# First layer norm: the second tile of each group normalised on VectorE instead of ScalarE

## What was changed

Of each group ScalarE normalises the first tile only. VectorE normalises the second, by subtracting the mean and multiplying by the inverse, right after it has made the inverse and the shift of that group and before it takes the moments of the next one. It signals this on a semaphore of its own, for which the store and the transposes wait too, and it waits itself for the store that frees the buffer.

```diff
+        second_xn = sem("second_xn")
...
             for g in range(NG):
                 sp.wait_ge(L[0].xn, g + 1)
+                sp.wait_ge(second_xn, g + 1)
                 sp.dma_start(pair(xn_v[0], g)[:, :, 0:H - 1], xn_f[g % 4][:, :, 1:H]).then_inc(L[0].xn_stored[g % 4], 16)
...
-            def normalise(l, dst, g, b, first=0):
+            def normalise(l, dst, g, b, first=0, tiles=2):
 
                 act.wait_ge(l.norm_in, g + 1)
-                for u in range(2):
+                for u in range(tiles):
...
-                    normalise(L[0], xn_f[k], g + 1, k % 2)
+                    normalise(L[0], xn_f[k], g + 1, k % 2, tiles=1)
...
                 pe.wait_ge(l.xn, g + 1)
+                if l is L[0]:
+                    pe.wait_ge(second_xn, g + 1)
...
+            def normalise_second(g):
+
+                wait(dve, L[0].xn_stored[g % 4], 16 * (g // 4))
+                b = g % 2
+                dve.wait_ge(L[0].norm_in, g + 1)
+                v.tensor_scalar(xn_f[g % 4][:, 1, :], xs[:, 2 * g + 1, :], mv[b][1][:, 0:1], small[:, 13 + 2 * b:14 + 2 * b],
+                                ALU.subtract, ALU.mult).then_inc(second_xn, 1)
+
...
             scale_and_shift(l, 0, 0)
+            normalise_second(0)
 
             for g in range(NG):
...
                 if g + 1 < NG:
                     scale_and_shift(l, g + 1, (g + 1) % 2)
+                    normalise_second(g + 1)
                 if g + 2 < NG:
                     moments(l, g + 2, g % 2)
```

More of the change, by code:

```diff
@@ L270, in __init__ @@
                 s = self.s = lambda name: sem(f"{name}{n}")
-                self.var, self.sd, self.norm_in, self.xn = s("var"), s("sd"), s("norm_in"), s("xn")
+                self.var, self.sd, self.xn = s("var"), s("sd"), s("xn")
+                if n != 1:
+                    self.norm_in = s("norm_in")
                 self.x_T, self.x_hi, self.x_lo = s("x_T"), s("x_hi"), s("x_lo")
@@ L586, in _ @@
             sqrt_var(L[0], 1, 1)
-            normalise(L[0], xn_f[0], 0, 0)
+            normalise(L[0], xn_f[0], 0, 0, tiles=1)
             act.wait_ge(bias_zeroed, 1)
```

## What the kernel has to compute

```python
def _layernorm(x, axis=-1, eps=1e-05):
    m = jnp.mean(x, axis=axis, keepdims=True)
    v = jnp.var(x, axis=axis, keepdims=True)
    return (x - m) / jnp.sqrt(v + eps)
...
logits = x @ router_weight
top_vals, top_idx = jax.lax.top_k(logits, K)
...
x = x + 0.5 * _L0_ffn_ref(_layernorm(x, axis=-1), ...)
x = x + _L0_attn_ref(_layernorm(x, axis=-1), ...)
x = x + 0.5 * _L0_ffn_ref(_layernorm(x, axis=-1), ...)
```

## Where the time went without the edit

| | us |
|---|---|
| median of three runs | 742.97 (741.84 to 743.29) |
| profiled execution, its own time | 742.88 |
| span of the profile | 741.0 |
| TensorE matmuls busy | 607.9 (82%) |
| VectorE busy | 456.5 (62%) |
| ScalarE busy | 360.5 (49%) |
| GpSimd busy | 413.5 (56%) |

### Its profile

The page is one execution under the profiler, slowest core; times in us unless marked ns, Lnnn a source line. Parts: engine busy times, 40 slices in busy tenths (PEclk is TensorE's granted clock), DMA queues, the critical chain, the costliest instruction groups (busy, mean ns, idle before and its releaser), DMA issues.

```text
span 741.0 us, 13825 instructions
## 1 busy us (share of the span) xinstructions
PE 607.9 (82%) x3898; PEld 536.7 (72%) x3899; DVE 456.5 (62%) x1130; ACT 360.5 (49%) x800; POOL 413.5 (56%) x444
## 2 busy tenths in 40 slices
PE   3782479999999998779997799549999999999700
PEld 3781368888888887757776699438888888888600
DVE  5458946555555554378885588694555555555356
ACT  4884424545454544368886254233555545455300
POOL 2447375777777774359996100006677777776400
PEclk9999989999999999999999999659999999999955
DMA  9666132322322231434531443202222232322189
GB/s 326 220 218 148 15 118 76 93 96 95 99 94 99 96 97 47 141 115 130 155 114 57 142 156 101 57 1 86 79 94 94 95 102 93 95 94 81 50 313 366
DMA packets 52018, 88.01 MB, mean 119 GB/s; under 512 B 15634, under 2 KB 31425, under 8 KB 51468
## 3 DMA queue, kind: packets, MB, share of 16 engines
q1 hardware_dynamic: 21334, 43.69, 17.9%
q0 software_dynamic: 13664, 35.42, 15.1%
q10 hardware_dynamic: 16982, 8.43, 3.8%
HBM read 53.96 MB, written 35.39 MB: 121 GB/s over the span
## 4 chain that ended last, share of the span: by engine, by line
PE 62%; DVE 12%; DMA 8%; POOL 7%; ACT 4%; issue 4%; SPq 1%; ACTq 0%; DVEq 0%; POOLq 0%
PE ps L812 15%; PE ps L814 15%; PE ps L813 15%; PE ps L803 10%; DMA work<-y_dram 4%; PE ps L807 3%; POOL aT_lo L515 2%; PE ps L830 2%; DMA xn_dram<-work 2%; DVE xs L1336 1%; PE ps L867 1%; POOL work L505 1%; POOL xn_lo L509 1%; DVE work L1250 1%; ACT work L558 1%
## 5 line engine op out<-in xcount | busy, mean ns | idle before, releaser
L476 POOL DMA_INDIRECT y_dram<-work,sidx x142 | 143.1, 1008 | 73.4 <-issue 42.2
L468 POOL DMA_INDIRECT work<-xn_dram,gidx x142 | 145.9, 1028 | 46.2 <-issue 42.5
L803 PE MATMUL ps<-cst,work 128*128 128x128 f32 x824 | 132.8, 287 | 29.8 <-ACT work L558 21.5
L803 PEld LDWEIGHTS ps<-cst,work 128*128 128x128 f32 x824 | 104.4, 149 | 43.2 <-issue 13.5
L812 PE MATMUL ps<-up_hi,xT_hi 128*128 x284 | 118.7, 418 | 0.5 <-DVE xT_lo L1280 0.5
L814 PE MATMUL ps<-up_hi,xT_lo 128*128 x284 | 112.3, 395 | 0.0
L813 PE MATMUL ps<-up_lo,xT_hi 128*128 x284 | 112.2, 395 | 0.0
L662 ACT ACTIVATE work<-ps 128x256 f32<-128x256 f32 x142 | 54.7, 385 | 108.8 <-PE ps L814 108.8
L1295 DVE TENSOR_SCALAR work<-ps 128x256 f32<-128x256 f32 x142 | 59.8, 421 | 66.5 <-ACT work L662 65.9
L671 ACT ACTIVATE work<-ps,slot_gate 128x256 f32<-128x256 f32 x142 | 59.8, 472 | 81.2 <-PE ps L814 81.2
L1277 DVE SCALAR_TENSOR_TENSOR slot_gate<-work,sign,second 128x1 f32<-128x1 f32 x142 | 25.5, 219 | 101.2 <-ACT xT_hi L648 101.2
(11 more groups left out here) (154 smaller groups left out, 1401.5 us busy)
## 6 DMA issues: line engine op xcount, KB each, us to landing
work<-y_dram SPq DMA_DIRECT2D x32, 512.0 KB, 5.2
xs<-L_attn_x SPq DMA_DIRECT2D x4, 1024.0 KB, 9.8
work<-L_ffn_gate_up_proj SPq DMA_DIRECT2D x8, 512.0 KB
q_dram<-work ACTq DMA_DIRECT2D x16, 256.0 KB, 2.3
work<-q_dram SPq DMA_DIRECT2D x16, 256.0 KB, 2.8
out<-xs SPq DMA_DIRECT2D x16, 256.0 KB, 5.9
xn_dram<-work SPq DMA_DIRECT2D x16, 255.0 KB, 3.6
xn_dram<-work ACTq DMA_DIRECT2D x16, 255.0 KB, 2.2
```

Source lines behind the costliest of these rows:

```text
L468: pool.indirect_dma_start(xg[:, k, u, 1:H + 1], None, xn_dram[n], bass.IndirectOffsetOnAxis(ap=gidx[:, 2 * s + u:2 * s + u + 1], axis=0)). ...
L476: pool.indirect_dma_start(y_dram[n], bass.IndirectOffsetOnAxis(ap=sidx[:, 2 * s + u:2 * s + u + 1], axis=0), ysb[:, k, u, :], None, bounds ...
L803: ins = nc.tensor.transpose(ps[:, bank, k:k + P], src[:, u, c * P:(c + 1) * P], ident)
```

## Forecast, written ahead of the run

Expert 5's load was taken to end the first layer norm: gains of 0.4 to 0.8 us less 0.4 us for its late fold, so routing 0.0 to 0.5 us earlier and 742.7 us, range 741.6 to 743.9 us.

## On the chip

Change in run time: +0.52%.

The changed kernel takes 747.12 us (median of 13 runs, 744.92 to 749.44) against 743.29 us for the kernel before in 13 runs: ratio 1.0052, 95% interval 1.0038 to 1.0066. It is 3.8 us slower, and neither the 742.7 us forecast nor its range holds.

What follows compares the result with a forecast made beforehand.

Steps and rivals of the forecast that it cites:

- a shorter normalisation gains only at TensorE's wait of 1.24 us: First layer norm: only TensorE's 1.24 us wait for normalised rows, in groups where ScalarE also splits weights, can shrink.
- the transposes gain 0.13 us a cycle: First layer norm, groups with weights: 0.54 us saved on ScalarE less 0.41 us later split leaves transposes 0.13 us earlier.
- the operation costs 0.41 us, the same as in a later stage: VectorE's added tensor_scalar in the first layer norm takes 0.41 us, as on the same shape in a later stage.
- the fold is 0.4 us late: VectorE's weight fold, for which ScalarE already waits 0.32 us, comes about 0.4 us later after the normalisation.
- the saved activation: One of ScalarE's two normalising activations per group goes away: half of 1.09 us, so 0.54 us a group.
- The side named as the strongest for a slower kernel: Every fold late, ScalarE's saving becomes waiting: four cycles add 0.4 us each, 744.6 us; slower by over 0.2%: chance 0.10.
- the load of expert 5 ends the stage and moves by what the cycles gain: First layer norm's end: expert 5's load follows expert 3's split, gaining 0.4 to 0.8 us less its fold's 0.4 us.

## Looking back

### Why the prediction was wrong

**The main cause.** VectorE's new operation stands ahead of the moments (mean and variance), in a loop that passes through ScalarE's root of the variances, VectorE's inverse, shift, second tile and moments, and the next root. It used up the slack of that loop, and the time for which VectorE's shift and second tile stand still beside GpSimd's low parts now goes straight into the pace. The starts of the roots show it: 0.46 + 0.75 + 0.73 + 0.76 = 2.70 us of the 62.59 - 59.02 = 3.57 us by which the last logits come later arise in the four groups with such a collision. With GpSimd's low parts cut to 8 of 256 columns in both kernels, the change cost 0.43 us and not 3.8. With the moments taken ahead of the second tile, and the collisions left in, the kernel took 742.57 us beside 742.04 for the kernel before. Either remedy is enough, so both conditions are needed.

**That a shorter normalisation gains only at TensorE's wait of 1.24 us.** As a reading of the kernel before this is right: in the groups without weights TensorE's transposes followed on without a wait, and in the changed kernel they mostly do still. But TensorE's wait in a group with weights is now 1.83 us.

**That the transposes gain 0.13 us a cycle.** This is the step that failed. The cycle of three groups went from 41.06 - 32.29 = 8.77 us to 43.09 - 33.59 = 9.50 us, 0.73 us longer. The sum weighed one activation of ScalarE against one operation of VectorE on the way to the weight split and never went round the other loop. That loop now takes 2.38 us from root to root without a collision (36.74 to 39.12 us), as long as the 2.40 us of the kernel before (34.69 to 37.09), and 43.09 to 46.24 = 3.15 us with one. The difference to 2.40 us is the lost 0.75 us of a cycle.

**That the operation costs 0.41 us, the same as in a later stage.** Right when GpSimd is idle (0.41 us), wrong beside it: 0.70 to 0.89 us in the four groups that lost time, 0.49 us in one more. The shift, which the prediction did not count at all because it does not change, went from 0.16 to between 0.62 and 0.66 us in three groups, by its new timing alone. In the kernel before it started 0.12 us before the end of a GpSimd instruction (41.69 us, end at 41.81) and lost nothing; now it starts just after one has begun (43.71 us, begun at 43.60) and ends with it, at 44.33 us.

The Trainium skill, "SBUF — State Buffer", section "Who interferes with whom", says that a VectorE instruction with two inputs in SBUF contends with a GpSimd instruction that reads SBUF, that tensor_scalar can enter a two-port mode in which it contends too, and that the one that issues later blocks fully. The trace agrees on what collides: the shift has two SBUF inputs, the second tile is a tensor_scalar, and both are long only beside GpSimd. The two bn_stats of a group, which take the moments and have one input each, take 0.74 to 0.75 us together with GpSimd at work or not. It agrees on the order for the shift at 43.71 us; for the second tile at 25.26 us, which took 0.89 us beside a GpSimd row that starts at 25.27 us, the starts are too close to tell.

**That the fold is 0.4 us late.** Right: ScalarE waited 0.81 us for it and not 0.32, 0.49 us more. It cancels against the saved activation, which is 1.09 - 0.60 = 0.49 us by the rows and not 0.54. From the root ahead of a group's weights to the next one it is 39.12 to 43.09 = 3.97 us, before 37.09 to 41.06 = 3.97 us. The side named as the strongest for a slower kernel, late folds adding 1.6 us and 744.6 us, had the direction and not the mechanism.

**That the load of expert 5 ends the stage and moves by what the cycles gain.** Right in form: its fold started 3.51 us later (58.25 to 61.76 us). The last logits moved as far, 3.57 us, so either chain would have shown the loss.

**What was not thought of at all.** VectorE now waits for the store of the first group before it writes a second tile in that buffer, and the moments behind it wait as well. The next root came 0.85 us later. Of this 22.40 - 21.99 = 0.41 us is that the store itself landed later. Why is not shown: in the kernel before with nothing but GpSimd's work cut it landed at 22.52 us. The rest, 0.44 us, is the order: the root starts 24.38 - 22.40 = 1.98 us after the store, before 23.53 - 21.99 = 1.54 us. With GpSimd's work cut in both kernels the changed one was 0.57 us late at this root, with the store 0.20 us later; with the moments ahead of the second tile the delay was gone.

**What ScalarE's relief was worth.** It paid for the late fold and no more. With the new operation added on VectorE and both tiles left to ScalarE, the group with the weights took 4.37 us from root to root and not 3.97, and the collision cost 0.28 us a cycle: a cycle of 9.45 us. With the activation taken away the first of these losses was gone, but there the shift collided too, 0.75 us in all, and the cycle was 9.50 us. The nearly equal cycles are a coincidence of two sums. The kernel without the relief took 744.27 us, 1.0031 times the kernel before (1.0010 to 1.0052). It began to route 3.14 us later in its profiled execution, 0.67 us of it by a store that landed later; 3.14 us is 0.42% and lies inside that interval. Which of the two kernels is the faster the runs do not settle, as the changed one took 1.0052 times (1.0038 to 1.0066).

### What to carry to other kernels

Before work is moved to an engine that looks idle, go round every loop that passes through that engine and ask what its idle time is waiting for: here VectorE's waits for the root were the slack that hid everything else. Put the moved operation behind the one that the next iteration's partner is waiting for; the same operation, two lines lower, cost nothing that could be measured.

An operation's time comes from rows with the same neighbours. VectorE's operations that read two inputs in SBUF or run as tensor_scalar should be priced with GpSimd at work if it is at work there, and so should those the change doesn't touch but shifts in time. The Trainium skill, "SBUF — State Buffer", section "Summary: rules for kernel authors", says of a pair that would collide: "Schedule whichever is off the critical path". In the kernel with the moments ahead of the second tile, that tile was out of the loop through the root: it still took 0.53 us beside GpSimd, TensorE waited 0.67 us for it, and the kernel took 742.57 us.

### What the runs showed of the hardware

A shift on 128x2 elements, 0.16 us alone, took up to 0.66 us beside GpSimd instructions of 0.72 us, and at most 0.34 us beside pieces of 0.32 us: the wait goes with what is left of GpSimd's instruction, not with the size of VectorE's. Started 0.12 us before the end of one, it took its 0.16 us.

Short pieces do not always help. A fold of 128x1024 with two inputs in SBUF, 1.19 us alone, took 3.36 us beside eight GpSimd pieces that lasted 2.25 us together, about the sum: it seems to have waited for all eight and not only for the one that was running. Earlier in the same kernel it was the other way round: a fold and a piece both start at 38.31 us, the fold takes 1.19 us and the piece 1.37 us. So which of the two waits is a matter of timing, and how the next one is chosen stays open. And the pieces themselves cost more, 4.53 us for sixteen of 64 columns where four of 256 took 2.77 us.
